# Moments of the second residual: single statistics between the last cross-attention steps' other work, and two shared roots

**Profile.** One profiled execution on the slowest core, in us unless ns is written; L12 is line 12 of the kernel. 1 busy time (PEld: TensorE's weight loads), 2 busy tenths in 40 slices (PEclk: granted clock), 3 DMA queues, 4 the chain that ended last, 5 costly groups with the idle time before them and its releaser, 6 DMA issues. The chain is left out here.

```text
span 1980.4 us, 31961 instructions
## 1 busy us (share of the span) xinstructions
PE 1806.7 (91%) x10689; PEld 1542.9 (78%) x10702; DVE 1169.6 (59%) x3050; ACT 975.5 (49%) x2325; POOL 539.2 (27%) x459
## 2 busy tenths in 40 slices
PE   4999999999999999699975799999999999967876
PEld 3899999999999999588864688788888888755664
DVE  7444444444444444666546577777777777755885
ACT  3454545455545554533314445554545454426773
POOL 0232323232323232000000243433434434213432
PEclk9999999999999999799987899999999999978997
DMA  4201011110101020255413011010110110000000
GB/s 162 97 23 64 21 74 38 47 64 21 64 21 64 21 76 31 85 170 169 127 41 125 11 51 46 16 45 21 40 49 12 49 46 14 24 0 1 27 27 33
DMA packets 40562, 104.81 MB, mean 53 GB/s; under 512 B 5056, under 2 KB 6720, under 8 KB 38720
## 3 DMA queue, kind: packets, MB, share of 16 engines
q1 hardware_dynamic: 40512, 104.17, 15.5%
HBM read 70.60 MB, written 25.17 MB: 48 GB/s over the span
## 5 line engine op out<-in xcount | busy, mean ns | idle before, releaser
L1338 POOL TENSOR_TENSOR head_raw<-head_raw,x_rr 128x512 f32<-128x512 f32 x128 | 133.2, 1040 | 258.9 <-DVE x_rr L1431 258.9
L554 DVE CUSTOM_DVE_ANT_0 a_prob<-a_s,a_mask 128x128 f32<-128x128 f32 x256 | 59.1, 286 | 199.3 <-PE a_s L626 197.4
L1374 ACT ACTIVATE head_raw<-head_raw,x_nb 128x256 f32<-128x256 f32 x256 | 128.3, 502 | 85.6 <-DVE x_nb L1457 79.4
L53 PE MATMUL a_bank<-a_wv_hi,xT_hi 128*128 128x256 f32 x512 | 146.0, 285 | 0.0
L55 PE MATMUL a_bank<-a_wv_hi,xT_lo 128*128 128x256 f32 x512 | 143.9, 281 | 0.0
L54 PE MATMUL a_bank<-a_wv_lo,xT_hi 128*128 128x256 f32 x512 | 142.4, 278 | 0.0
L533 DVE SCALAR_TENSOR_TENSOR a_sk<-a_e,a_sk 128x256 f32<-128x256 f32 x64 | 28.3, 442 | 178.2 <-ACT a_sk L454 178.2
L382 POOL TENSOR_TENSOR a_prob<-a_prob,a_rr 128x512 f32<-128x512 f32 x64 | 66.6, 1041 | 235.3 <-DVE a_rr L566 235.3
L473 ACT ACTIVATE a_prob<-a_prob,a_nb 128x128 f32<-128x128 f32 x256 | 99.2, 389 | 58.9 <-DVE a_nb L559 58.9
L453 ACT ACTIVATE a_e<-a_bank 128x256 f32<-128x256 f32 x128 | 48.9, 382 | 157.0 <-PE a_bank L55 157.0
L1452 DVE CUSTOM_DVE_ANT_0 head_raw<-x_s,t_mask 128x256 f32<-128x256 f32 x256 | 98.5, 422 | 37.4 <-PE x_s L55 24.7
(11 more groups left out here) (298 smaller groups left out, 5648.2 us busy)
## 6 DMA issues: line engine op xcount, KB each, us to landing
attT<-a_att SPq DMA_DIRECT2D x32, 512.0 KB, 2.6
head_raw<-attT SPq DMA_DIRECT2D x16, 1024.0 KB, 6.2
head_raw<-in_xw SPq DMA_DIRECT2D x8, 1024.0 KB, 7.1
x_qr<-x_rot_swap SPq DMA_DIRECT2D x128, 64.0 KB, 2.0
X<-in_x SPq DMA_DIRECT2D x4, 1024.0 KB, 8.8
raw_q<-in_wq SPq DMA_DIRECT2D x8, 512.0 KB, 5.2
raw_k<-in_wk SPq DMA_DIRECT2D x8, 512.0 KB, 6.0
raw_v<-in_wv SPq DMA_DIRECT2D x8, 512.0 KB, 6.8
```

Of the source, the lines that this page charges most:

```text
L53: pe.matmul(out, lh, rh, start=first, stop=False)
L554: ins = dve.tensor_tensor_reduce(prob[:, h, t, :], s_ps[h][:, t * P:(t + 1) * P], mask[:, :], 1.0, -3e38, ALU.add, ALU.max, mx[:, h, t:t + 1])
L1338: pool.tensor_tensor(prob[:, t], prob[:, t], rr[:, t, :].unsqueeze(2).to_broadcast([P, 2, KEYS]), ALU.mult).then_inc(p_ready, 1)
L1374: ins = act.activation(prob[:, t, h, :], prob[:, t, h, :], ACT.Exp, bias=nb[:, t, h:h + 1], scale=X_SCALE, accum_out=rs[:, t, h:h + 1])
```

**Timings so far.**

- median of three runs: 1980.97 us (1979.35 to 1984.89)
- profiled execution: own time, span: 1982.47 us, 1980.4 us
- PE busy over the span: 1806.7 us (91%)
- DVE busy over the span: 1169.6 us (59%)
- first score reduction (L1452) of the last pair's four steps starts at: 1667.24, 1687.73, 1709.34, 1732.40 us
- last small operation of the norm (L1501): 1766.80 us
- first normalized tile of the feed-forward stage (L1838): 1767.28 us

**Reference program.**

```python
def _layernorm(x, axis=-1, eps=1e-05):
    m = jnp.mean(x, axis=axis, keepdims=True)
    v = jnp.var(x, axis=axis, keepdims=True)
    return (x - m) / jnp.sqrt(v + eps)
...
    x = x + _L0_attn_ref(_layernorm(x, axis=-1), L0_attn_Wq, L0_attn_Wk, L0_attn_Wv, L0_attn_Wo, L0_attn_betas)
    x = x + _L0_xattn_ref(_layernorm(x, axis=-1), ctx_2048, itok_BxS_0_1023, L0_xattn_W_kvc, L0_xattn_W_dq, L0_xattn_W_uq, L0_xattn_W_qr, L0_xattn_W_uk, L0_xattn_W_kr, L0_xattn_W_uv, L0_xattn_W_o)
    x = x + _L0_ffn_ref(_layernorm(x, axis=-1), L0_ffn_w_up, L0_ffn_w_down)
```

**Modification.** The statistics of single tiles are taken at up to three places within each of the last three steps, instead of in a block of four with their variances at the end of each. The variances of tiles 0 to 11 are formed together after the last step, and share one root; those of tiles 12 to 15 share the second. The additions of the last chunk's tiles 0 and 1 now stand ahead of the first root's VectorE part, those of tiles 2 and 3 behind it. In step c = 1 tiles 0 and 1 are taken (ahead of the `ao` split); in c = 2 tiles 2, 3, 4, 5; in c = 3 tiles 6, 7, 8, 9; after the last step 10 and 11.

```diff
--- before.py
+++ after.py
@@ -82,6 +82,11 @@
     return S
 
 
+def span(n, parts):
+
+    return slice(n * TILES // parts, (n + 1) * TILES // parts) if isinstance(parts, int) else slice(*parts[n])
+
+
 def moments(dve, X, S, x_loaded, n, parts):
 
     tiles = range(n * TILES // parts, (n + 1) * TILES // parts)
@@ -100,7 +105,7 @@
 def inverse_root(dve, S, n, parts):
 
 
-    at = slice(n * TILES // parts, (n + 1) * TILES // parts)
+    at = span(n, parts)
     std, rstd, done = S["std"][:, at], S["rstd"][:, at], S["rstd_ready"]
     dve.wait_ge(S["std_ready"], n + 1)
     dve.reciprocal(rstd, std).then_inc(done, 1)
@@ -1274,6 +1279,8 @@
         def is_at(g, value):
             return isinstance(g, int) and g == value
 
+        NORMAL_PARTS = (0, TILES - CT), (TILES - CT, TILES)
+
         def folds_a(p, c):
 
             return c == 2 and not is_at(p, PAIRS - 1)
@@ -1401,8 +1408,8 @@
             queries(0)
             rotary(0)
             over_steps(act, step)
-            for c in range(CHUNKS):
-                root(act, S, c, CHUNKS)
+            for n in range(2):
+                root(act, S, n, NORMAL_PARTS)
 
         @block.vector
         def _(dve):
@@ -1437,11 +1444,22 @@
                     dve.tensor_tensor(X[:, c * CT + j, :], bank[j % 2][:, :], X[:, c * CT + j, :],
                                       ALU.add).then_inc(out_added, 1)
 
-            def normal_terms(c):
-
-                dve.wait_ge(out_added, 4 * (STEPS - CHUNKS + c) + 4)
-                alone(dve, lone["dve"])
-                moments(dve, X, S, None, c, CHUNKS)
+            def statistics_of(tiles):
+
+                for t in tiles:
+                    dve.wait_ge(out_added, 4 * (STEPS - CHUNKS) + t + 1)
+                    alone(dve, lone["dve"])
+                    dve.bn_stats(S["st"][:, t, :], X[:, t, :]).then_inc(S["stats_done"], 1)
+
+            def variances(n):
+
+                at = span(n, NORMAL_PARTS)
+                for t in range(at.start, at.stop):
+                    dve.wait_ge(S["stats_done"], t + 1)
+                    dve.bn_aggr(S["mv"][:, t, :], S["st"][:, t, :]).then_inc(S["aggr_done"], 1)
+                dve.wait_ge(S["aggr_done"], at.stop)
+                dve.tensor_scalar(S["var_eps"][:, at], S["mv"][:, at, 1], EPS, None,
+                                  ALU.add).then_inc(S["var_ready"], 1)
 
             def step(g, p, c, nxt):
                 before = (c - 1) % CHUNKS
@@ -1457,6 +1475,9 @@
                     dve.tensor_scalar(nb[:, t, :], mx[:, t, :], -X_SCALE, None, ALU.mult).then_inc(nb_done, 1)
                     if t:
                         reciprocal(g, t - 1)
+                last = is_at(p, PAIRS - 1) and not is_at(c, 0)
+                if last and c >= 2:
+                    statistics_of((CT * c - 6,))
                 reciprocal(g, CT - 1)
                 if nxt:
                     queries(g + 1)
@@ -1465,12 +1486,16 @@
                 if nxt:
                     rotary(g + 1)
                 for b in range(2):
+                    if last and c >= 2 and b == 1:
+                        statistics_of((CT * c - 5,))
                     for i in (2 * b, 2 * b + 1):
                         dve.wait_ge(pt_hi, 4 * g + i + 1)
                         dve.tensor_tensor(probT[1][:, i], pt_ps[i % 2][:, :], probT[0][:, i].bitcast(F32),
                                           ALU.subtract).then_inc(pt_ready, 1)
                     if not is_at(g, 0):
                         output(g - 1, before, (2 * b, 2 * b + 1))
+                if last:
+                    statistics_of((CT * c - 4, CT * c - 3))
                 for b in range(2):
                     dve.wait_ge(av_hi, 2 * g + b + 1)
                     dve.tensor_tensor(ao[1][:, b], av_ps[b][:, :], ao[0][:, b].bitcast(F32),
@@ -1480,8 +1505,6 @@
                     alone(dve, lone["dve"])
                     dve.tensor_scalar(F["t"][:, bass.ds(p * PIECE, PIECE)], piece[:, :], -1.0, None,
                                       ALU.max).then_inc(written, 1)
-                if is_at(p, PAIRS - 1) and not is_at(c, 0):
-                    normal_terms(before)
                 if c == 0:
                     for h in range(2):
                         dve.wait_ge(b_hi, 2 * p + h + 1)
@@ -1493,11 +1516,14 @@
             rotary(0)
             dve.wait_ge(T["x1_loaded"], 16)
             over_steps(dve, step)
-            for c in range(CHUNKS):
-                if c == CHUNKS - 1:
-                    output(STEPS - 1, c, range(CT))
-                    normal_terms(c)
-                inverse_root(dve, S, c, CHUNKS)
+            statistics_of((10, 11))
+            variances(0)
+            output(STEPS - 1, CHUNKS - 1, range(2))
+            inverse_root(dve, S, 0, NORMAL_PARTS)
+            output(STEPS - 1, CHUNKS - 1, (2, 3))
+            statistics_of(range(TILES - CT, TILES))
+            variances(1)
+            inverse_root(dve, S, 1, NORMAL_PARTS)
             dve.scalar_tensor_tensor(out=F["shift"][:, :], in0=F["mv"][:, :, 0], scalar=-1.0, in1=F["rstd"][:, :],
                                      op0=ALU.mult, op1=ALU.mult).then_inc(shift_done, 1)
```

**After the run.** Change in run time: -0.58%.

The changed kernel took 1970.66 us (median of 6 runs, 1965.83 to 1973.83), the kernel before in the same session 1981.99 us (6 runs, 1979.35 to 1985.28). The ratio is 0.9942, 95% interval 0.9928 to 0.9956: some 11.3 us faster. The profiled execution has a span of 1971.3 us against 1980.4.

A forecast was written before the change was run, and what follows sets the result against it. TensorE was taken to bound the kernel where the change acts. The terms 4.6 + 1.8 + 6.0 - 0.5 sum to 11.9 us gained, so 1969.0 us, range 1965.5 to 1973.5.

The forecast's parts named there:

- TensorE's gaps at the two step boundaries: Last pair's steps: TensorE idles 2.28 us behind VectorE's block of moments; two such gaps on the path, about 4.6 us gained.
- The low clock behind the gaps: Two stretches with a gap: granted clock 0.91; half of the 1.8 us in each counted as felt, 1.8 us for both.
- The cost of the single statistics: Within the steps: single statistics overrun their pauses by perhaps 0.1 to 0.4 us, in all 0.5 us lost.
- The end of cross attention: Behind the last step: additions about 3.3 us sooner, twelve matmuls at 2.4 GHz about 2.7 us less; 6 us gained.
- The feed-forward stage: After the norm: begins with the same long wait and the same low clock as before; no term in the sum.

**Why the prediction was right, and where it was not.**

The forecast was 11.9 us less, 1969.0 us; measured were 11.3 us less, 1970.66 us, and 13.5 us less in a second session by the ratio. The main cause of the gain is that VectorE no longer stands in TensorE's way in the last steps and behind them. Four statistics with their variances, 2.9 us at a stretch, had held up the reading of the score banks at two step boundaries, and a third such block with three roots had held up the additions that TensorE's last two tiles wait for. In the trace the last three steps take 55.19 us instead of 61.94, and the way from the last step's end to the last addition 5.92 us instead of 12.05.

To tell the parts of the first length, these rows are used, the reductions of the last tile in the last step, before and after:

```profile
1737.06 0.42 DVE L1452 CUSTOM_DVE_ANT_0 head_raw<-x_s,t_mask 128x256 f32<-128x256 f32 x1 [1.09 <-PE x_s L55]
```

```profile
1729.61 0.42 DVE L1470 CUSTOM_DVE_ANT_0 head_raw<-x_s,t_mask 128x256 f32<-128x256 f32 x1
```

- **TensorE's gaps at the two step boundaries, forecast at 4.6 us.** Right. They were 2.29 and 2.28 us long and are gone.
- **The low clock behind the gaps, forecast at 1.8 us as half of what the mean clock of 0.91 makes.** The mechanism was right, the size too small. The clock in the two stretches rose from 0.91 to 1.00. Step c = 1, with a gap at its end, is 2.39 us shorter; step c = 2, with a slow stretch at its beginning and a gap at its end, 3.93 us, so some 1.6 us of it go with the clock. In the last step, which begins with the second slow stretch, the four tiles' first reductions come in 3.67 us instead of 4.66, another 1.0 us. By this working it is 2.6 us for both.
- **The cost of the single statistics, forecast at 0.5 us.** Right in size, though it falls on one step. Steps c = 1 and c = 2 take 19.22 and 19.13 us, no more than the 19.26 us of a step ahead of them that has no statistics (first reductions at 1647.98 and 1667.24 in the trace before). The last step loses 0.56 us behind its reductions (13.17 us instead of 12.61 to its end), which I put down to its four statistics, so that 0.43 us are left of its gain. In sum the steps gave 6.75 us in the trace where 5.9 were forecast. With the single statistics in the steps, and behind the last step the old order of three roots ahead of all additions, the kernel took 1978.2 us against 1984.33 before, 6.1 us less.
- **The end of cross attention, forecast at 6.0 us: additions 3.3 us sooner, and TensorE's twelve matmuls 2.7 us quicker at the full clock.** Right: 6.13 us. The twelve matmuls begin 3.66 us sooner behind the last step's end, and from there to the last addition it takes 3.05 us instead of 5.52, 2.47 less. Three roots of 1.0 us each no longer stand ahead of the additions, and TensorE's wait of 4.05 us became 0.39 us.
- **The feed-forward stage, forecast as unchanged, with the same long wait of TensorE ahead of it and the same low clock.** This step failed. The long wait is the same (6.30 us against 6.55), the clock is not. The stage took 217.8 us in the first profiled execution against 213.6 before, at a clock of 0.87 instead of 0.90; 4.2 of the 13.1 us gained ahead of it were lost there. In a second execution of the very same kernel it took 212.2 us at 0.91. Its length is not a constant that a sum can leave out: in eight profiled executions with the same code in this stage it lay between 212.2 and 222.3 us, and went with the granted clock.

That this can swallow a whole gain was seen with the part behind the last step alone: the blocks of four statistics stayed at the steps' ends, but the first two additions stood ahead of one shared root. The norm then ended 5.5 us sooner after the last step, and the kernel took 1985.13 us, as before (ratio 1.0007), with a stage of 222.3 us in the profiled execution. Holding the norm back by 5.3 us with VectorE work whose results nobody reads left the time where it was (ratio 1.0003, stage 216.3 us). Filling TensorE's wait ahead of the stage with 24 unread matmuls instead took it to a ratio of 0.998 (stage 214.6 us). That the forecast hit the total so closely is thus in part luck: the stage, which it took as constant, gave 4.2 us back in one execution of the changed kernel and 1.4 us more in another.

That the time goes with the clock also shows without any change to the code. In the 39 runs of the kernel before in the two later sessions, the eight with a mean clock of 0.962 took 1986.5 us on average, the nine at 0.966 took 1982.3 us, and the one at 0.971 took 1977.1 us.

The Trainium skill, on the page "TensorE: Matmul & The Clock Gate", section "HAM oscillation — how this bites in real kernels" (HAM is the page's name for what sets the clock), tells that waits of TensorE between bursts let its clock fall, so that the next burst starts slow. The trace before agrees at the end of cross attention: behind the wait of 4.05 us the matmuls of 512 columns follow each other at 0.43 us, and behind the wait of 0.39 us in the changed kernel at 0.23 us. At the step boundaries the bursts behind the gaps of 2.29 and 2.28 us started at the full clock and turned slow only 0.4 and 1.3 us later. The same page of the Trainium skill, section "What's actually happening", says that how many matmuls run slow varies between runs of one kernel; the stage's head, from the norm to its first result, agrees: it had a clock of 0.74 in one execution of the changed kernel and of 0.79 in the other.

What stays open is why the part behind the last step is worth nothing alone and some 7.3 us on top of the freed steps (ratios 0.9969 and 0.9932), and why the filler matmuls give about 5 us in the one kernel and nothing in the other (0.993 with, 0.9932 without). Each stage length is of one execution. Even the start of the last pair's second step, with the same code ahead of it, lies between 1685.84 and 1688.50 us in the eight executions, so that a difference of 2 or 3 us between two traces is not yet one between kernels. The clock's history differs between all of these kernels; the runs show that the stage's length goes with the clock, not what steers the clock there. It was not the length of the wait alone: with TensorE idle for 11.88 us ahead of it the stage took 216.3 us, with 6.54 us it took 222.3.

**What to carry to other kernels.**

A block of small work on an engine that is not the bottleneck costs time when it stands in front of the read that frees the bottleneck's buffer: here a block of 2.9 us held TensorE for 2.3 us, and the lower clock behind it took another 1 to 1.6. Cut into pieces that fit the pauses already there, the same work cost nothing in two of three steps and 0.56 us in the third. Put what the bottleneck engine waits for (here two additions) ahead of what only the next stage needs (here the roots); the additions then came 3.7 us sooner. And where a stage with many short TensorE bursts follows, a gain ahead of it is not certain to reach the end: look at the granted clock of that stage in more than one execution, and judge by ratios over many runs.

**What the runs showed of the hardware.**

- Adding work made a kernel faster: 24 matmuls of 512 columns with no reader, in TensorE's wait ahead of the feed-forward stage, took the kernel with only the part behind the last step changed from a ratio of 1.0007 (interval 0.9994 to 1.0019) to 0.998 (0.9967 to 0.9992).
- Adding 5.44 us of VectorE work on the path into the last stage cost 0.6 us of the median (1985.13 and 1985.74 us, in two sessions whose runs of the kernel before were at 1984.33 and 1985.2).
- Behind gaps of 2.29 and 2.28 us TensorE's matmuls ran for 0.4 and 1.3 us at the full clock (0.12 us apart) and only then at half of it (0.21 us apart).
- One shared root is nearly free in width: the reciprocal of 12 columns took 0.22 us and that of 4 columns 0.18, so that one root of five operations takes 1.0 us for twelve tiles where three took 3.0.
